# One GpSimd addition for the rotary rotation, and the first layer norm's deviations two tiles at a time

## What was changed

The rotation of a key or query becomes one GpSimd addition of 512 columns: the second product is made with a sine whose sign depends on the half, and is read with the halves exchanged. ScalarE makes the table of signed sines once. GpSimd computes the first norm's deviations of tiles i+1 and i+2 together at even steps i (from 2 on), where it computed that of tile i+2 at every step. Two small buffers of the tail (aT, att) come to share memory with others.

```diff
+        sin_s = sb("sin_s", [P, T, 2 * HP], F32)
...
-        aT = sb("aT", [P, 2, P], F32)[0:CW]
+        aT = gw_half[0:CW, :, 0:P]
...
-        att = sb("att", [P, NQ, CW], F32)
+        att = esc
...
-            def first_scale(t):
-                norm_scale(1, st1[:, t], t)
+            def first_scale(t, n=1):
+
+                v = st1[:, t:t + n]
+                pool.wait_ge(s["stats1"], t + n)
+                pool.tensor_tensor(v[:, :, 2], v[:, :, 1], consts[:, 0:1].broadcast_to([P, n]), ALU.add)\
+                    .then_inc(s["eps1"], n)
+                pool.wait_ge(s["eps1"], t + n)
+                pool.tensor_tensor(v[:, :, 3], v[:, :, 2], consts[:, 1:2].broadcast_to([P, n]), ALU.pow)\
+                    .then_inc(s["rstd1"], n)
...
-            def rope_add(t, t1, t2, r, mul, add1, add):
+            def rope_add(t, t1, t2, r, mul, add):
 
                 pool.wait_ge(s[mul], t + 1)
-                pool.tensor_tensor(halves(r)[:, :, 0, :], halves(t1)[:, :, 0, :], halves(t2)[:, :, 1, :],
-                                   ALU.subtract).then_inc(s[add1], 1)
-                pool.tensor_tensor(halves(r)[:, :, 1, :], halves(t2)[:, :, 0, :], halves(t1)[:, :, 1, :],
-                                   ALU.add).then_inc(s[add], 1)
+                pool.tensor_tensor(halves(r), halves(t1), halves(t2)[:, :, ::-1, :], ALU.add).then_inc(s[add], 1)
...
                 if tile(i):
                     x_lo(i)
-                if tile(i + 2):
-                    first_scale(i + 2)
+                if i % 2 == 0 and tile(i + 1):
+                    first_scale(i + 1, min(2, T - i - 1))
...
+            def sines_with_signs():
+                act.wait_ge(w_in["rope"], 16)
+                act.activation(sin_s[:, :, 0:HP], rope_s[:, 1], ACT.Copy, scale=-1.0).then_inc(s["sin_set"], 1)
+                act.activation(sin_s[:, :, HP:HD], rope_s[:, 1], ACT.Copy).then_inc(s["sin_set"], 1)
...
             first_norm(0)
             x_hi(0)
+            sines_with_signs()
             for i in range(1, T + 1):
...
-                dve.scalar_tensor_tensor(heads(t2), heads(ps[:, :]), st1[:, t, 3:4],
-                                         over_heads(rope_s[:, 1, t]), ALU.mult, ALU.mult).then_inc(s[mul], 1)
+                dve.scalar_tensor_tensor(per_head(t2), per_head(ps[:, :]), st1[:, t, 3:4],
+                                         sin_s[:, t].unsqueeze(1).broadcast_to([P, HEADS, HD]), ALU.mult, ALU.mult)\
+                    .then_inc(s[mul], 1)
...
                 if t == 0:
                     dve.wait_ge(w_in["rope"], 16)
+                    dve.wait_ge(s["sin_set"], 2)
...
-    rope = -np.stack([np.cos(ang), np.sin(ang)]).reshape(2, T, P, HD // 2).transpose(2, 0, 1, 3).astype(np.float32)
+    rope = np.stack([-np.cos(ang), np.sin(ang)]).reshape(2, T, P, HD // 2).transpose(2, 0, 1, 3).astype(np.float32)
```

More of the change, by code:

```diff
@@ L172, in decoder_kernel @@
             bn1_done stats1 eps1 rstd1 norm1_set normed1
-            ones_set wk_sum wq_part wq_sum wsum_set kc_set qc_set
+            ones_set sin_set wk_sum wq_part wq_sum wsum_set kc_set qc_set
             xTh_set xTl_first xTl_set K_done Q_done Y_done
-            xh_set xl_set kmul qmul kadd1 kadd qadd1 qadd kh_set kl_set ksum_set q_set acc_zero
+            xh_set xl_set kmul qmul kadd qadd kh_set kl_set ksum_set q_set acc_zero
             ksum_mm ksb_set y_out_a y_out_d Y_last kvt_mm kvt_set M_mm mh_set ml_set
@@ L196, in per_head @@
             return ap.rearrange("p (h n) -> p h n", h=HEADS)
-        def over_heads(ap):
-            return ap.unsqueeze(1).broadcast_to([P, GR, HP])
         def f32(ap):
@@ L375, in k_rope @@
                     pool.wait_ge(s["kl_set"], t - 1)
-                rope_add(t, kT1[:, t % 2], kT2[:, t % 2], kr[:, t % 2], "kmul", "kadd1", "kadd")
+                rope_add(t, kT1[:, t % 2], kT2[:, t % 2], kr[:, t % 2], "kmul", "kadd")
             def q_rope(u):
@@ L381, in q_rope @@
                     pool.wait_ge(s["q_set"], u)
-                rope_add(u, qT1, qT2, qr, "qmul", "qadd1", "qadd")
+                rope_add(u, qT1, qT2, qr, "qmul", "qadd")
             def key_chunks():
@@ L793, in rope_mul @@
                 dve.scalar_tensor_tensor(heads(t1), heads(ps[:, :]), st1[:, t, 3:4],
-                                         over_heads(rope_s[:, 0, t]), ALU.mult, ALU.mult)
-                dve.scalar_tensor_tensor(heads(t2), heads(ps[:, :]), st1[:, t, 3:4],
-                                         over_heads(rope_s[:, 1, t]), ALU.mult, ALU.mult).then_inc(s[mul], 1)
+                                         rope_s[:, 0, t].unsqueeze(1).broadcast_to([P, GR, HP]), ALU.mult, ALU.mult)
+                dve.scalar_tensor_tensor(per_head(t2), per_head(ps[:, :]), st1[:, t, 3:4],
+                                         sin_s[:, t].unsqueeze(1).broadcast_to([P, HEADS, HD]), ALU.mult, ALU.mult)\
+                    .then_inc(s[mul], 1)
             def k_centre(t):
```

## The computation

```python
def _rope(x, cos, sin):
    x1 = x[..., 0::2]
    x2 = x[..., 1::2]
    r1 = x1 * cos - x2 * sin
    r2 = x1 * sin + x2 * cos
    return jnp.stack([r1, r2], axis=-1).reshape(x.shape)

def _L0_attn_ref(x, Wq, Wk, Wv, Wo):          # x is (2, 2048, 512), 16 heads of 32
    ...
    q = jax.nn.relu(_rope(q, cos, sin))
    k = jax.nn.relu(_rope(k, cos, sin))
    v_pad = jnp.pad(v, ((0, 0), (0, 0), (0, 0), (0, 1)), constant_values=PAD_VAL)
    vk = jnp.einsum('bhke,bhkd->bhed', v_pad, k)
    num = jnp.einsum('bhed,bhld->bhle', vk, q)
    attn = num[..., :-1] / (num[..., -1:] + EPS)
    ...
    return out @ Wo

x = x + _L0_attn_ref(_layernorm(x, axis=-1), L0_attn_Wq, L0_attn_Wk, L0_attn_Wv, L0_attn_Wo)
x = x + _L0_xattn_ref(ctx_1024, _layernorm(x, axis=-1), L0_xattn_W_a, L0_xattn_W_p, L0_xattn_V_p)
x = x + _L0_ffn_ref(_layernorm(x, axis=-1), L0_ffn_rhs)
```

## Where the time went without the edit

| what | value |
|---|---|
| time, median of 3 runs | 178.19 us (177.41 to 179.63) |
| profiled execution, its own time | 178.31 us |
| its span, slowest core (core 4) | 176.5 us |
| PE busy | 156.8 us (89%), 718 matmuls |
| DVE busy | 134.8 us (76%), 260 instructions |
| ACT busy | 80.6 us (46%), 159 instructions |
| POOL busy | 120.4 us (68%), 155 instructions |

### Profiler output for the unedited kernel

How to read it: one execution, slowest core, us unless ns; L and a number is a source line. 1 busy time by engine, 2 the same in 40 slices (tenths; PEclk the granted TensorE clock), 3 DMA queues, 4 the chain that set the end, 5 groups by cost and what they waited for, 6 DMA issues and landing times.

```text
span 176.5 us, 2433 instructions; the slowest of 8 cores (172.9 to 176.5 us)
## 1 busy us (share of the span) xinstructions
PE 156.8 (89%) x718; PEld 119.2 (68%) x718; DVE 134.8 (76%) x260; ACT 80.6 (46%) x159; POOL 120.4 (68%) x155
## 2 busy tenths in 40 slices
PE   7986597999969799999799999999999999985862
PEld 7644385777748489888588888776785889652231
DVE  1528999999999961989998788864378535899664
ACT  5427726633654304239171824624307346776240
POOL 1028999999999993929999986653594443285740
PEclk9999999999999999999999999999999999999555
DMA  4963595159301089396301303000000000000203
GB/s 166 206 228 149 130 319 175 58 189 340 137 36 54 5 256 350 105 313 201 119 14 27 20 0 59 4 0 0 0 0 0 2 4 0 4 0 18 101 4 119
DMA packets 11143, 17.26 MB, mean 98 GB/s; under 512 B 2601, under 2 KB 3241, under 8 KB 11130
## 3 DMA queue, kind: packets, MB, share of 16 engines
q1 hardware_dynamic: 11130, 17.10, 32.8%
HBM read 16.05 MB, written 1.05 MB: 97 GB/s over the span
## 4 chain that ended last, share of the span: by engine, by line
PE 32%; DVE 29%; DMA 15%; issue 9%; POOL 6%; ACT 5%; SPq 2%; DVEq 0%; POOLq 0%; ACTq 0%
PE bank L1178 20%; DVE acc L870 6%; DMA xin<-in_x 5%; DMA x_own<-in_x 5%; DVE bank L787 5%; DMA xt<-in_x_T 4%; DVE kT L795 3%; DVE bn L851 3%; DVE R L860 2%; PE bank L1400 2%; PE bank L1326 2%; PE bank L1335 2%; PE bank L1423 2%; SPq L251 1%; DVE wql L771 1%
## 5 line engine op out<-in xcount | busy, mean ns | idle before, releaser
L1178 PE MATMUL bank<-wkh,R 128*128 128x512 f32 x152 | 51.2, 398 | 2.1 <-POOL R L360 2.1
L1178 PE MATMUL bank<-R 128*128 128x512 f32 x192 | 48.2, 401 | 5.2 <-DVE R L860 5.0
L1178 PEld LDWEIGHTS bank<-R 128*128 128x128 f32 x192 | 35.3, 188 | 15.7 <-DVE R L860 7.7
L1178 PEld LDWEIGHTS bank<-wkh,R 128*128 128x128 f32 x152 | 28.5, 188 | 9.1 <-POOL R L360 2.9
L360 POOL TENSOR_TENSOR R<-xt,R 128x512 fp32r<-128x512 f32 x15 | 19.9, 1325 | 15.6 <-ACT R L503 15.6
L1178 PE MATMUL bank<-wkl,R 128*128 128x512 f32 x76 | 29.7, 391 | 0.0
L368 POOL TENSOR_TENSOR R<-xn,R 128x512 fp32r<-128x512 f32 x16 | 22.9, 1433 | 2.1 <-ACT R L503 1.7
L531 ACT ACTIVATE R<-kr 128x512 fp32r<-128x512 f32 x16 | 10.0, 628 | 21.8 <-POOL kr L353 21.8
L870 DVE SCALAR_TENSOR_TENSOR acc<-kr,acc 128x512 f32<-128x512 f32 x16 | 19.8, 1235 | 0.0
L503 ACT ACTIVATE R<-xt 128x512 fp32r<-128x512 f32 x16 | 10.0, 623 | 18.1 <-DMA xt<-in_x_T 17.9
L351 POOL TENSOR_TENSOR kr<-kT 128x256 f32<-128x256 f32 x16 | 13.7, 859 | 5.6 <-DVE kT L795 5.6
(11 more groups left out here) (144 smaller groups left out, 255.8 us busy)
## 6 DMA issues: line engine op xcount, KB each, us to landing
xt<-in_x_T SPq DMA_DIRECT2D x16, 256.0 KB, 6.2
xin<-in_x SPq DMA_DIRECT2D x12, 256.0 KB, 4.3
stage_k<-in_wk SPq DMA_DIRECT2D x4, 256.0 KB, 4.5
stage_q<-in_wq SPq DMA_DIRECT2D x4, 256.0 KB, 5.5
stage_k<-in_wa_T SPq DMA_DIRECT2D x1, 1024.0 KB, 6.9
x_own<-in_x SPq DMA_DIRECT2D x4, 256.0 KB, 6.3
stage_q<-in_rhs_T SPq DMA_DIRECT2D x1, 1024.0 KB, 8.2
wv_s<-in_wv SPq DMA_DIRECT2D x1, 1024.0 KB, 9.9
```

Of the source, the lines that this page charges most:

```text
L1178: last = pe.matmul(ps, a(c), m(c), start=opens and c == 0 and k == 0, stop=closes and c == n - 1 and k == 2)
```

## Timing with the edit

The edit cost 11.4% of the run time.

| | before | after |
|---|---|---|
| time, median | 177.80 us (176.31 to 179.63, 4 runs) | 197.81 us (196.27 to 204.8, 4 runs) |
| ratio | | 1.114, 95% interval 1.106 to 1.121: slower |
| profiled execution, its own time | 178.31 us | 198.51 us |
| its span, slowest core | 176.5 us (core 4) | 196.6 us (core 0) |
| median granted TensorE clock of a die's cores | 0.973, 0.969 | 0.940, 0.939 |

A forecast was written before the change was run, and what follows sets the result against it. GpSimd and VectorE were taken to bound the key loop up to 60 us, TensorE nearly saturated after. Losses of 3.8, 2 x 1.4 and about 1 us, called about 7, less 1 to 2, gave 184 us (179.5 to 187.5).

The forecast's parts named there:

- The late deviation: Key loop, step 2: VectorE's bias waits behind GpSimd's rotation, two subtractions and deviations, starting near 28.6 instead of 24.8; 3.8 us lost.
- step 10: Key loop, step 10, where x arrives late: the pairing was to add about 1 us.
- The odd steps stay near 5.8: Key loop, odd steps: expected to stay near 5.8 us each, so no loss was counted there.
- Take 1 to 2 us off, as the engines hinder each other less: Deduction from the summed loss of about 7 us: less GpSimd and VectorE interference, and shorter rotations at the loop's end.
- Steps 4 and 6: Key loop: products, rotation, subtractions, deviations, bias, centre, products in a chain of 7.3 us where 5.9 were; adds 2 x 1.4 us.
- GpSimd relieved by 0.9 us per tile: GpSimd, per tile: one wide addition replaces two halves, and one pair of small operations goes per two tiles; 0.9 us saved.
- TensorE inherits the delay: After 60 us TensorE is nearly saturated, so little of the key loop's delay is hidden behind it.
- The other side: Rival: VectorE's sums shrink from 1.78 to 0.6 us, odd steps fall to 5.0, time 177 us; no separate chance given.

## Afterwards

### Why the prediction was wrong

The time before was 177.8 us; 184 us (179.5 to 187.5) was forecast with slower at 0.73, and 197.8 us was measured. The direction and one mechanism were right, the size was not. A step is in what follows the time from VectorE's products of one key tile to those of the next; steps 2 to 7 are where two thirds of the loss lie.

**Main cause.** The changed kernel makes the deviation that VectorE's next bias waits for later, behind three wide GpSimd operations and never before the statistics of the tile behind, and it makes GpSimd's step coarser and in phase with VectorE's operations on SBUF. From the products of tile 1 to those of tile 7, an interval that took 36.7 us before and 50.0 us after, that cost 13.2 us of the 20: 5.3 us of VectorE waiting for deviations, and 7.7 us of VectorE operations stretched beside GpSimd. Moving the pair ahead of the rotation, with all else kept, brought 197.8 to 185.8 us. With the pairing alone the interval grew by 9.6 us, nearly all waits; with the rotation alone by 2.3 us, all of it stretched operations; with both by 13.2 us. With the wide addition cut in two and all else of the change kept it grew by 9.6 us, again nearly all waits.

**The late deviation, right at step 2, with some luck in the number.** The forecast had the first late bias lose 3.8 us. Measured on core 4, from the start of the second products of tile 1 to the bias: 8.74 us where it was 5.07, so 3.7 us. The chain behind it (rotation, two subtractions, deviations, bias) was the one in the trace, but it took 5.2 us where 4.65 had been said, and GpSimd was free for it 3.5 us after those products, not 4.2: two misses that nearly cancel. VectorE was idle 2.8, 1.4 and 1.2 us at steps 2, 4 and 6; the last is the wait for the pair behind the statistics of its second tile, which the forecast had not. For step 10 about 1 us was said. VectorE waited there for 1.2 to 3.0 us, but steps 9 and 10 together took 19.4 us where they had taken 19.2, so next to nothing was lost by it. The parts of the forecast, 3.8, 2.8 and 1 us, add up to 7.6 us, which it called about 7.

**"The odd steps stay near 5.8", wrong.** They took 7.0 us, and this is the step that failed first. Steps 3, 5 and 7, for which nothing was counted, lost 3.4 us together; steps 2, 4 and 6, for which 6.6 us were counted, lost 9.8. The forecast took VectorE's durations from the kernel before and did not ask what they were beside. With the stall at even steps, and with less work of its own, GpSimd catches up, so that its three wide operations begin only when the key products are done, opposite the sum and the wq operation; each such meeting takes 1.70 us from start to start. With the wide addition cut in two, at unchanged arithmetic, the odd steps were 5.9 us again.

**"Take 1 to 2 us off, as the engines hinder each other less", wrong in sign.** GpSimd's busy time did fall, from 120.4 to 112.4 us, but the stretched part of VectorE's operations up to tile 7 went from 6.3 to 14.1 us. Steps 4 and 6, put at 7.3 us, took 8.5 and 10.1. In step 4 VectorE's wait is the 1.4 us that had been said, and the other 1.1 us are the wq operation, which met a wide GpSimd operation as the sum of keys did. In step 6 two such operations did.

**"GpSimd relieved by 0.9 us per tile", half of it, and worth nothing.** Undisturbed, one addition of 512 columns started 1.2 us ahead of the next operation, near the 1.25 us that had been said, and the deviations went from two pairs of small operations to one. In the loop, beside VectorE's sum, the addition took 1.54 us, and over the kernel GpSimd was busy 8.0 us less, 0.5 us per tile. And the lag of GpSimd, some 4 us behind VectorE's products before the change, was what kept its wide operations beside VectorE's work on the bank: with the rotation alone, steps 3 to 5 took 5.4 to 6.0 us while a lag of 4.1 to 2.9 us lasted, and steps took 7.0 us once it was used up (0.9 us).

**The table of signed sines, put at nothing.** The forecast had no term for it. VectorE's first products waited for it for 0.5 to 1.0 us, and the products of tile 1 came 0.7 us later. With the pairing, and the additions in halves, they came 1.0 us earlier with the old table than with the new one.

**"TensorE inherits the delay", right.** The 13.2 us are not made good behind tile 7; another 4.0 us (62.6 to 66.6) are lost there. VectorE waits for deviations in steps 8 to 14 too (1.33, 1.21, 1.21 and 0.98 us at steps 8, 10, 12, 14 on core 4) and every sum of keys there takes 1.78 us. How much of the 4 us comes from TensorE's lower granted clock was not separated; up to tile 7 the account of VectorE closes without it, and the time is the same on cores with a mean clock of 0.88 and of 0.93 there.

**The other side** (sums shrink to 0.6 us, 177 us) did not come: the sums are at 1.78 us in nearly every step.

What stays open: with the bias moved behind the products and the addition cut in two, the kernel took 186.6 us, not 178 to 183. Up to tile 7 the same two terms (2.5 us of waits and 3.1 us of stretched operations more than before) account for it. Of the rest, 1.0 us lies ahead of the products of tile 1 and 1.5 us between tile 7 and the last tile, which were not traced further. The width of the addition is worth 3.6 us of the 13.2 where the pairing is kept; what it is worth without the pairing was not measured.

### What to carry to other kernels

Batching small operations saves their issue cost but delays the first result to the time of the last, and lets it start only with the last of its inputs: read what waits for it in each engine's program order, place the batch ahead of the long operations, and look where the last input is made. Where two engines disturb each other, an engine's lag is part of the schedule. Shortening its work can move its long operations opposite the other's sensitive ones, so list, for each long operation, what it will run beside, and price a meeting by the length of the operation that is met (1.10 us for one of 1.25 here, 0.55 for one of 0.70), not by busy shares.

### What the runs showed of the hardware

A VectorE operation with two inputs in SBUF (128x512 f32, 0.60 us from start to start alone) took 1.70 us beside GpSimd operations of 512 columns (1.25 us alone) and 1.15 us beside one of 256 (0.70 alone): nearly one whole GpSimd operation is waited out at each, so cutting GpSimd's work finer was cheaper for VectorE though it is no less work. The forecast had expected the reverse. Statistics from one SBUF input, and operations on a bank, were not longer (0.68 and 0.74 us).

TensorE's granted clock fell to 0.50, that is 1.2 GHz, around a gap in the loop that had been shorter before, and where the clock had then stayed at full. Windows of core 4 (engines' busy us and counts, PEclk, DMA share, GB/s), after and then before:

```profile
20.00:25.00 5.00, 4.06 (x10) 3.19 (x11) 4.23 (x7) 2.59 (x4) 5.00 (x5) 0.50 0.97 231
```

```profile
20.00:25.00 5.00, 3.81 (x16) 3.11 (x17) 4.70 (x10) 2.38 (x4) 4.92 (x6) 1.00 0.80 205
```

TensorE had waited 3.64 us for VectorE's low part after, 2.20 us before, and its next twelve products took 5.44 us where they had taken 3.04. That the longer gap is the reason was not tested by an edit. The busy share hides the loss: it is larger after (4.06 of 5 us) with 10 products in place of 16.
